# GpSimd scales the attention probabilities and takes their low parts; DMAs turn the slice weights; outputs add up in place

### What does this kernel compute?

```python
h = einsum('bnk,ek->bne', patches(x), W) + b          # 32 images, 441 tokens, 768 -> 256
z = layernorm(h)
q, k, v = split(z @ Wqkv)                              # 8 heads of 64
adj = the 32 nearest other tokens of each token, by distance of z
attn = softmax(where(adj, q @ k.T * 64 ** -0.5, -inf))
h = h + (attn @ v) @ Wout + bout
z = layernorm(h)
fx = z @ W_fx + b_fx
w = softmax(((z @ W_x + b_x) @ W_slice + b_slice) / clip(temperature, 0.1, 5.0))   # slice weights
token = (w.T @ fx) / (sum of w over the tokens + 1e-5)                              # 64 slices per head
token = attention of the slices among themselves (W_q, W_k, W_v)
h = h + (w @ token) @ W_out + b_out
```

### What does the change do?

- The scaling of the probabilities by the reciprocal of their sum, and their low parts, go to GpSimd: it scales `probs` in place, ScalarE rounds to the high part, GpSimd subtracts. VectorE has neither any more.
- `probs` and its row values have three buffers; row minima wait for the low parts of three steps before. `parts` keeps two.
- A DMA transpose turns each tile of the slice weights into `swT`, issued from the same queue as the others. TensorE's transposes, their ring slots and ScalarE's evictions go.
- Outputs are added into `h2` in place and stored from there; `res` goes. The next image's `h2` waits for the store.
- Small operations of VectorE (adding epsilon, negating the mean, scaling the sums of the slice weights, two of the setup) go to GpSimd.
- The lists of pieces of all engines and the two rings' slots are written in a new order.

```diff
+PROBS = 3
+def probs_place(i, s):
+    return (i * STEPS + s) % PROBS
...
-        probs = [sb(f"probs{b}", [P, 2, TOKENS]) for b in range(2)]
+        probs = [sb(f"probs{b}", [P, 2, TOKENS]) for b in range(PROBS)]
         parts = [sb(f"parts{b}", [P, 2, 2 * NP], fp16) for b in range(2)]
...
@@ sync
+            def turn_sw(i, t):
+                if i > 0 and t == 0:
+                    sp.wait_ge(*rest.holds("out", i - 1, NT - 1))
+                sp.wait_ge(sw_low, i * NT + t + 1)
+                take_wait()
+                if t < NT - 1:
+                    sp.dma_start_transpose(swT[:, :, :, cols_of(t)].rearrange("p x c k -> p (x c) k"),
+                                           sw_hl[:, t, :, :].rearrange("p x n -> p (x n)")).then_inc(swT_in, 16)
+                else:
+                    sp.dma_start_transpose(swT3[:, :, :, :].rearrange("p x c k -> p (x c) k"), sw_hl[:, t, 0, :])\
+                      .then_inc(swT_in, 16)
...
-                                 res[:, 0:NT - 1, :]).then_inc(out_stored, 16)
+                                 h2_of[i][:, 0:NT - 1, :]).then_inc(out_stored, 16)
...
@@ tensor
-            def turn_sw(i, t):
-                pe.wait_ge(sw_low, i * NT + t + 1)
-                bank_ = empty(rest, "swT", i, t)[:, :].bitcast(fp16)
-                src = sw_hl[:, t, :, :].rearrange("p x n -> p (x n)") if t < NT - 1 else sw_hl[:, t, 0, :]
-                for n in range(2 * PAIRS if t < NT - 1 else PAIRS):
-                    last = nc.tensor.transpose(bank_[:, cols_of(n)], src[:, cols_of(n)], identh_s[:])
-                last.then_inc(rest.full_of("swT"), 1)
...
@@ scalar
             def high_parts(i, s):
-                act.wait_ge(rec_ready, i * STEPS + s + 1)
                 if i * STEPS + s >= 2:
                     act.wait_ge(turned[s % 2], turned_count(*((i, s - 2) if s >= 2 else (i - 1, s + STEPS - 2))))
                     take_wait()
                 for j in range(2):
-                    n = 2 * (s % 2) + j
-                    A_(parts[s % 2][:, 0, j * NP:j * NP + TOKENS], probs[s % 2][:, j, :], ACT.Copy, scale=rec[:, n:n + 1])\
-                        .then_inc(part_high, 1)
+                    act.wait_ge(scaled, i * TILES + 2 * s + j + 1)
+                    A_(parts[s % 2][:, 0, j * NP:j * NP + TOKENS], probs[probs_place(i, s)][:, j, :], ACT.Copy).then_inc(part_high, 1)
...
@@ vector
-                    if i * STEPS + s >= 2:
-                        dve.wait_ge(part_low, i * TILES + 2 * (s - 2) + 2)
+                    if i * STEPS + s >= PROBS:
+                        dve.wait_ge(part_low, i * TILES + 2 * (s - PROBS) + 2)
...
-            def low_parts(i, s):
-                for j in range(2):
-                    n = 2 * (s % 2) + j
-                    own = slice(j * NP, j * NP + TOKENS)
-                    dve.wait_ge(part_high, i * TILES + 2 * s + j + 1)
-                    V.scalar_tensor_tensor(out=parts[s % 2][:, 1, own], in0=probs[s % 2][:, j, :], scalar=rec[:, n:n + 1],
-                                           in1=parts[s % 2][:, 0, own], op0=ALU.mult, op1=ALU.subtract)\
-                     .then_inc(part_low, 1)
...
-                elif i > 0:
-                    dve.wait_ge(*rest.gone("out", i - 1, t))
+                elif i > 0 and t == 0:
+                    dve.wait_ge(out_stored, 32 * i)
                 dve.wait_ge(*rest.holds("proj", i, t))
...
-                    last = V.scalar_tensor_tensor(out=res[:, t, :], in0=bank_[:, 0:E], scalar=1.0 / RAISED,
+                    last = V.scalar_tensor_tensor(out=h2_of[i][:, t, :], in0=bank_[:, 0:E], scalar=1.0 / RAISED,
                                                   in1=h2_of[i][:, t, :], op0=ALU.mult, op1=ALU.add)
...
@@ gpsimd
+            def scale_probs(i, s):
+                pool.wait_ge(rec_ready, i * STEPS + s + 1)
+                for j in range(2):
+                    n = 2 * probs_place(i, s) + j
+                    G_.tensor_scalar(probs[probs_place(i, s)][:, j, :], probs[probs_place(i, s)][:, j, :], rec[:, n:n + 1], None, ALU.mult)\
+                      .then_inc(scaled, 1)
+
+            def low_parts(i, s):
+                pool.wait_ge(scaled, i * TILES + 2 * s + 2)
+                for j in range(2):
+                    own = slice(j * NP, j * NP + TOKENS)
+                    pool.wait_ge(part_high, i * TILES + 2 * s + j + 1)
+                    G_.tensor_tensor(parts[s % 2][:, 1, own], probs[probs_place(i, s)][:, j, :], parts[s % 2][:, 0, own], ALU.subtract)\
+                      .then_inc(part_low, 1)
```

More of the change, by code:

```diff
@@ L149 @@
[L149 to L153, removed]
@@ new lines @@
+    ("logit", 2, 3), ("pv", 3, 1), ("proj", 3, 0), ("proj", 3, 1), ("fx", 2, 1), ("fx", 2, 2), ("fx", 2, 3),
+    ("token", 2, 0), ("token", 2, 1), ("z2T", 3, 0), ("tokenT", 2, 0), ("logit", 3, 0), ("logit", 3, 1),
+    ("tokenQ", 2, 0), ("s2", 2, 0), ("pv", 3, 2), ("pv", 3, 3), ("proj", 3, 2), ("proj", 3, 3), ("attnT", 2, 0),
+    ("fx", 3, 0), ("blend", 2, 0), ("z2T", 3, 1), ("fx", 3, 1), ("mix", 2, 0), ("mix", 2, 1), ("logit", 3, 2),
+    ("fx", 3, 2), ("fx", 3, 3), ("logit", 3, 3), ("out", 2, 0), ("out", 2, 1), ("out", 2, 2), ("out", 2, 3),
@@ L471, in _ @@
             turn(1, 5)
+            load(3, 0)
+            load(3, 1)
             turn(1, 6)
+            turn_sw(0, 0)
+            turn_sw(0, 1)
             turn(1, 7)
@@ L513, in _ @@
             turn(3, 13)
+            turn_sw(2, 2)
+            turn_sw(2, 3)
+            turn_sw(3, 0)
+            turn_sw(3, 1)
+            turn_sw(3, 2)
             store(2, 0)
+            turn_sw(3, 3)
             store(2, 1)
@@ L978, in _ @@
             proj(0, 3)
+            scores(1, 5)
+            scores(1, 6)
+            vals(1, 1)
             turn_z2(0, 0)
[L980 to L981 removed]
+            tok(2, 0)
             logits(0, 0)
             logits(0, 1)
[L984 to L986 removed]
+            tok(2, 1)
+            fxs(0, 0)
             tok(2, 2)
[L988 removed]
+            scores(1, 7)
+            scores(1, 8)
             turn_z2(0, 1)
@@ L1006, in _ @@
             gram(2, 0)
             gram(2, 1)
-            turn_sw(0, 0)
-            qk(2, "k", 0)
             fxs(0, 3)
-            turn_sw(0, 1)
+            pv(1, 0)
+            qk(2, "q", 0)
+            scores(1, 10)
+            scores(1, 11)
+            qk(2, "q", 1)
+            gram(2, 2)
+            gram(2, 3)
             tokens(0, 0)
             tokens(0, 1)
-            scores(1, 10)
-            scores(1, 11)
-            gram(2, 2)
+            scores(1, 12)
+            scores(1, 13)
@@ L1046, in _ @@
             scores(2, 3)
+            pv(1, 3)
+            vals(2, 0)
+            vals(2, 1)
             proj(1, 0)
@@ L1110, in _ @@
             qk(3, "k", 3)
+            pv(2, 2)
+            scores(3, 0)
+            scores(3, 1)
             outputs(1, 0)
             outputs(1, 1)
-            pv(2, 3)
             scores(3, 2)
             outputs(1, 2)
+            pv(2, 3)
             outputs(1, 3)
             scores(3, 3)
+            scores(3, 4)
+            vals(3, 0)
             proj(2, 0)
             proj(2, 1)
+            scores(3, 5)
+            vals(3, 1)
             proj(2, 2)
             proj(2, 3)
-            scores(3, 4)
-            vals(3, 0)
+            vals(3, 2)
+            scores(3, 6)
             turn_z2(2, 0)
-            vals(3, 1)
-            scores(3, 5)
+            vals(3, 3)
+            scores(3, 7)
             logits(2, 0)
@@ L1472, in _ @@
+            z(1, 0)
+            high_v(0, 1)
+            high_parts(0, 0)
+            high_parts(0, 1)
+            high_v(0, 2)
+            high_v(0, 3)
+            z(1, 1)
+            masks(0, 1)
+            high_q(0, 3)
+            exps(0, 2)
+            high_patches(2, 0)
+            high_k(0, 2)
+            high_k(0, 3)
+            high_parts(0, 2)
+            high_z(1, 0)
             exps(0, 3)
-            high_parts(0, 2)
-            high_v(0, 2)
-            high_q(0, 3)
+            high_z(1, 1)
@@ L1491, in _ @@
-            high_patches(2, 0)
-            high_parts(0, 7)
-            exps(0, 8)
-            exps(0, 9)
-            high_parts(0, 8)
-            high_parts(0, 9)
-            high_k(1, 1)
-            exps(0, 10)
+            exps(0, 8)
+            high_parts(0, 7)
+            high_parts(0, 8)
+            exps(0, 9)
+            exps(0, 10)
+            high_k(1, 1)
+            high_parts(0, 9)
+            high_patches(2, 1)
+            high_parts(0, 10)
+            high_q(1, 0)
+            high_q(1, 1)
@@ L1515, in _ @@
             exps(1, 1)
-            high_parts(1, 0)
+            high_k(1, 2)
+            high_out(0, 1)
+            masks(1, 1)
             high_out(0, 2)
             high_out(0, 3)
+            high_parts(1, 0)
+            high_v(1, 0)
+            exps(1, 2)
+            high_q(1, 3)
+            high_parts(1, 1)
+            exps(1, 3)
+            exps(1, 4)
```

(348 more changed lines are left out.)

1044 lines of the change are left out of this document (414 added, 630 removed), and 10 rows, old and new, of the table FRONT_SLOTS.

### What does the profiler show before the change?

How to read it: one execution, slowest core, us unless ns; L and a number is a source line. 1 busy time by engine, 2 the same in 40 slices (tenths; PEclk the granted TensorE clock), 3 DMA queues, 4 the chain that set the end, 5 groups by cost and what they waited for, 6 DMA issues and landing times. The chain is left out here.

```text
span 444.1 us, 9055 instructions; the slowest of 8 cores (438.6 to 444.1 us)
## 1 busy us (share of the span) xinstructions
PE 361.5 (81%) x3056; PEld 219.6 (49%) x3056; DVE 375.6 (85%) x1005; ACT 281.2 (63%) x589; POOL 116.8 (26%) x134
## 2 busy tenths in 40 slices
PE   4768968677788898988999997888789797898685
PEld 1534735222255553554557553545564465475464
DVE  0449999889998999999999999999999999656423
ACT  3261588635963788687845898676668889534341
POOL 4421542911102127403002473000012541024200
PEclk9889999868898998999999999999999999899969
DMA  6695117436673544525655265442336468400101
GB/s 162 148 312 149 35 25 136 87 76 122 110 150 88 92 85 83 84 53 73 85 114 123 55 96 102 84 82 44 68 61 104 90 138 126 85 3 0 42 0 42
DMA packets 123324, 40.14 MB, mean 90 GB/s; under 512 B 109740, under 2 KB 121744, under 8 KB 123280
## 3 DMA queue, kind: packets, MB, share of 16 engines
q1 hardware_dynamic: 123280, 39.57, 44.6%
HBM read 12.06 MB, written 1.81 MB: 31 GB/s over the span
## 5 line engine op out<-in xcount | busy, mean ns | idle before, releaser
L1317 ACT ACTIVATE probs<-probs,nmx 128x441 f32<-128x441 f32 x112 | 72.8, 654 | 22.6 <-DVE nmx L1910 22.4
L1925 DVE SCALAR_TENSOR_TENSOR parts<-probs,rec,parts 128x441 f16<-128x441 f32 x112 | 80.5, 766 | 3.5 <-ACT parts L1328 3.1
L1328 ACT ACTIVATE parts<-probs,rec 128x441 f16<-128x441 f32 x112 | 67.2, 657 | 18.1 <-DVE rec L1918 15.5
L1910 DVE CUSTOM_DVE_ANT_0 probs<-scores,mask 128x441 f32<-128x441 f32 x112 | 63.6, 612 | 0.6 <-DVE parts L1925 0.3
L2589 POOL TENSOR_TENSOR patches_l<-patches,patches_h 128x768 f16<-128x768 f32 x16 | 26.5, 1660 | 100.7 <-ACT patches_h L1243 100.7
L2596 POOL TENSOR_TENSOR rstd<-off,half_s 128x2 f32<-128x2 f32 x16 | 12.2, 761 | 146.8 <-DVE off L1837 146.8
L1879 DVE MATCH_REPLACE8 score<-top,score 128x441 f32<-128x441 f32 x64 | 38.2, 607 | 0.0
L1877 DVE MAX8 top<-score 128x8 f32<-128x441 f32 x64 | 36.2, 609 | 0.0
L531 PE MATMUL front<-wtok_h,patches_h 128*128 128x256 f16 x96 | 26.9, 280 | 8.1 <-DVE wtok_l L1782 3.4
L531 PE MATMUL front<-zT_h,wqkv_h 128*128 128x441 f16 x64 | 23.5, 368 | 10.4 <-DVE score L1863 4.3
L532 PE MATMUL front<-wtok_l,patches_h 128*128 128x256 f16 x96 | 26.9, 280 | 0.0
(11 more groups left out here) (308 smaller groups left out, 1129.5 us busy)
## 6 DMA issues: line engine op xcount, KB each, us to landing
patches<-xt SPq DMA_DIRECT2D x12, 384.0 KB, 5.3
patches<-xt SPq DMA_DIRECT2D x8, 192.0 KB, 4.1
out<-res SPq DMA_DIRECT2D x4, 384.0 KB
probsT<-wqkv SPq DMA_DIRECT2D x1, 1024.0 KB, 8.3
probsT<-parts SPq DMA_TRANSPOSE x62, 4.0
probsT<-wqkv SPq DMA_DIRECT2D x1, 512.0 KB, 9.2
probsT<-wfx SPq DMA_DIRECT2D x1, 512.0 KB, 7.6
probsT<-wxT SPq DMA_DIRECT2D x1, 512.0 KB, 8.3
```

What stands on the lines that cost most here:

```text
L1317: A_(probs[s % 2][:, j, :], probs[s % 2][:, j, :], ACT.Exp, scale=-1.0, bias=nmx[:, n:n + 1], accum_out=den[:, n:n + 1]).then_inc(exp_done, 1)
L1328: A_(parts[s % 2][:, 0, j * NP:j * NP + TOKENS], probs[s % 2][:, j, :], ACT.Copy, scale=rec[:, n:n + 1])\
L1910: V.tensor_tensor_reduce(out=probs[s % 2][:, j, :], in0=score_banks[2 * (s % 2) + j][:, 0:TOKENS], in1=mask[i % 2][:, t, 0:TOKENS], scale= ...
L1925: V.scalar_tensor_tensor(out=parts[s % 2][:, 1, own], in0=probs[s % 2][:, j, :], scalar=rec[:, n:n + 1], in1=parts[s % 2][:, 0, own], op0= ...
```

### How fast was the old version?

| | before |
|---|---|
| time, median of 3 runs | 450.08 us (448.38 to 450.32) |
| profiled execution, its own time | 446.0 us |
| span of its slowest core (others from 438.6) | 444.1 us |
| PE busy | 361.5 us (81%) |
| PEld busy | 219.6 us (49%) |
| DVE busy | 375.6 us (85%) |
| ACT busy | 281.2 us (63%) |
| POOL busy | 116.8 us (26%) |
| mean granted TensorE clock, core 0 | 0.952 |

### What was predicted before the run?

TensorE was to bound the 360 us middle stretch in VectorE's place: 294 us busy plus about 35 idle, 329 in place of 360, so 31 us less. Predicted 419 us, 405 to 440, with GpSimd the second limit.

### Faster or slower?

Slower: a run takes 9.7% more time than it did.

The changed kernel takes 492.75 us (492.02 to 493.87, 4 runs) where the kernel before took 449.35 us beside it: ratio 1.0965, 95% interval 1.0915 to 1.1016, slower by 43 us. The profiled execution took 492.6 us, its slowest core 490.8 us (core 4), the others from 484.5.

The account below looks back on a forecast made before the run.

Parts of the forecast that it names:

- VectorE is the limit before: Middle stretch, 40 to 400 us: VectorE 95% busy; losing 80.5 us of low parts and some 9 us of small operations.
- TensorE is then the limit: Middle stretch: TensorE needs about 294 us plus about 35 idle, 329 in place of 360, so 31 us less.
- The slice weights' turns by DMA are ready in time in the tail: Tail: the new DMA turns of the slice weights end before the mix is ready; no size given.
- GpSimd is the second limit: GpSimd: 112 subtractions of about 0.95 us and 112 scalings of 0.7 to 0.95 (estimate) add 185 to 213 us.
- About as tight as TensorE: GpSimd over the whole run: with its present 116.8 us, 300 to 330 us busy of a 419 us run.
- The third buffer pays for the longer trip of a step: Each step: the trip through GpSimd, some 1.7 us ahead of ScalarE's high part, is paid for by probabilities' third buffer.
- The way to the other side: Rival: GpSimd's 224 new operations take 1.5 us each, 117 + 336 us plus start, near 463 us; slower given 0.11.
- The two engines stretch each other: VectorE's 112 low parts, 676 ns median and up to 1612, seem a sign that VectorE and GpSimd slow each other.

### Why was the prediction wrong?

The forecast was 419 us (405 to 440), faster; the kernel took 492.75, slower than the 449.35 of before. **The main cause of the loss is GpSimd: the scaling of the probabilities takes it 1.40 us a tile of 128x441, 155 us in all, and with the low parts it is busy 388 us, 298 of the 320 us from 80 to 400 us.** With that one instruction written as a product of two tensors, at 0.92 us a tile, and nothing left out, the same kernel took 445.1 us. That is 1.2% below the kernel before (ratio 0.988, interval 0.982 to 0.995). With the scaling left out, so that the probabilities weren't normalised, it took 415.5 us. Of the 74 us between forecast and time, the form of the scaling is 47.7; the other 26 are there with the short form too.

- *VectorE is the limit before, and the change takes some 90 us off it.* Right: its busy time fell from 375.6 to 298.8 us, 77 less. (The durations of its instructions add up to 438 us before and 343 after, 95 less. Instructions that follow each other on a full VectorE overlap by some 0.1 us in the records, which a sum of groups counts twice and the page's share once.)
- *TensorE is then the limit, busy 294 us and idle some 35 in the middle, for 419 us.* Borne out for a kernel whose GpSimd has room: with the scaling left out, TensorE was the busiest engine at 83%, busy 287 of the 330 us from 40 to 370 and idle 43. The term that was forecast is there, and it didn't bound the kernel that was built.
- *The slice weights' turns by DMA are ready in time in the tail.* Nothing speaks against it: none of them is on the chain that ended last from 370 us on, and no wait for them is in the profile of the changed kernel.
- *GpSimd is the second limit: 112 subtractions of 0.95 us and 112 scalings of 0.7 to 0.95, 185 to 213 us, 300 to 330 with its old work.* This is the step that failed. The subtraction, scaled from a row of the same operation, took 1.04. The scaling had no row and took 1.40, half as much again as its upper bound. Together they are 267 us, and 388 with the rest. The range for the scaling ended at what a subtraction of two tensors was taken to cost; here the instruction with one tensor and a row scalar is dearer by 0.48 us than the product of two tensors. That difference alone, 55 us of GpSimd, was worth 47.7 us of time.
- *About as tight as TensorE at 330 us of a 419 us run.* This was the second slip in the same step. Ahead of 66 us and behind 431 us GpSimd's new work isn't there; from 60 to 430 us it was busy 347 of 370 us. With the short scaling and 333 us busy, 3 us above the forecast's range, the kernel took 445, not 419. GpSimd was then busy 75% of the span and 90% of the time from 60 to 385 us. Leaving the scaling out from there took 98 us off GpSimd and gave another 29.6 us; that edit shortens every step as well, so how much of the 29.6 is load stays open.
- *The third buffer pays for the longer trip of a step.* Not shown by itself: VectorE's row minima still waited 32.4 us for GpSimd's low parts. Where the move was made alone, with the two buffers and lists of before, the kernel took 551.1 us, VectorE waiting 74.5 us for them, though GpSimd was busy only 68% of the span.
- *The way to the other side: 1.5 us per new instruction, 463 us.* The mechanism came, the price didn't. The 224 instructions took 1.19 us on average, so 117 + 267 us where the rival had 117 + 336, and still the time was 30 us above the rival's. GpSimd's busy time plus a start is a floor; its own waits, and the end of the last image after it (the span ends 54 us after the last tile of probabilities is turned), come on top.
- *The two engines stretch each other: low parts of 676 ns in the median and up to 1612.* It was true of the kernel before, but not by the median: the 77 low parts of before during which GpSimd ran nothing took 676 ns too. It explains none of the loss: VectorE's row minima took 612 ns before and 613 after, and GpSimd's own new instructions varied by under 4%.

TensorE's clock was lower: granted 0.952 on the core profiled before and 0.892 after. From 80 to 160 us TensorE was busy 27 to 28 of 40 us and was granted 0.83 and 0.79 on average, between its two levels of 1.2 and 2.4 GHz; in the same stretches of the kernel before it was busy 29.6 and 34.9 us and was granted 0.81 and 0.94. Its 2944 matmuls were busy 374.8 us, and 344.9 us in the kernel without the scaling, where it was granted 0.963. The clock weighs little in the time: in one execution of the changed kernel the core granted 0.851 took 490.0 us and the one granted 0.919 took 487.4. That it fell because TensorE waited more is argued, as no run changed the one without the other.

Load and length of the chain were told apart only in part. 35 us of other work taken off GpSimd gave 17.8 us; 57.5 us of useless work added to the fast form cost 35.8 us; the scaling's 55 us were worth 47.7. So most of it is plain load. That the rest comes of where the scaling stands, with ScalarE and then the low part waiting for it, fits the numbers and is not shown.

What stays open: with the probabilities back on VectorE and the rest of the change kept, the kernel took 479.8 us, and 478.9 with the low parts in other places. That is 30 us more than before with no more work on VectorE (368.1 us against 375.6) and more gaps in it: 86% busy in the middle where it was 96%. The lists of the change may suit only a VectorE that is half idle, or a smaller part of the change costs by itself; no run parts these. It doesn't touch the main cause, since in the kernel as it was built one instruction's form turned the loss into a gain, and under the old lists the move alone lost 104 us, of which the same form gave 50.8 back.

### What carries over to other kernels?

Before moving work to GpSimd, find a row of the very instruction, operand kinds included: a multiply by a row scalar and a multiply by a broadcast tensor do the same thing and differ by half. Count the instructions that the move creates: the scaling had none of its own before. Sum the new load against the stretch where the work arises, not against the span, and ask what stands on it between two other engines. When a moved operation has no row, its upper bound belongs into the range, with the time that a full engine then gives.

### What did the runs show of the hardware?

GpSimd's multiply by a row scalar is slower than its product of two tensors: 1396 ns in the median against 921 ns for 441 fp32 columns in place, and within each of the two kernels they varied by under 4%. The Trainium skill, "GPSIMD Engine Reference", section 4.1, calls one-input operations "roughly line-rate" and two-input ones about twice as slow as VectorE's. The second holds here within its "about" (1035 ns for the subtraction, where VectorE's subtractions of 128x441, one operand from PSUM, took 607 to 617 in the mean, 1.7 times). The first doesn't hold for this instruction; the measurement decides. In its section 3.1 the page gives two-input operations some 2.6 cycles an element at 1.2 GHz; worked out from that, 441 columns take an estimated 956 ns. The traces have 921 and 1035.

VectorE's low parts of before, whose tensors both lie in SBUF, took 630 ns at the least and 2752 at the most. In the kernel before, VectorE's and GpSimd's instructions around 87 us (start, us):

```profile
86.54 4.59 DVE L1925 SCALAR_TENSOR_TENSOR parts<-probs,rec,parts 128x441 f16<-128x441 f32 x2
```

```profile
85.85 2.13 POOL L2585 TENSOR_TENSOR wlog_l<-swT,wlog_h 128x1024 f16<-128x1024 f32 x1
87.94 2.72 POOL L2626 TENSOR_TENSOR hX<-hX,bout_s 128x1024 f32<-128x1024 f32 x1
```

Two of them took 4.59 us instead of 1.26 while GpSimd ran two long instructions, and they end 0.5 us after those. The Trainium skill, "SBUF — State Buffer", section "Who interferes with whom", says that a VectorE instruction with two SBUF inputs contends with a GpSimd instruction that reads SBUF; this trace agrees. The 77 low parts during which GpSimd ran nothing took 662 to 695 ns, 676 in the mean; the 35 others took 964 in the mean, 15 of them more than 0.9 us. Against 676 ns that is 10 us over the run.
